# Second attention: rotations wait for the swap's read, the addition gates the swap, and the first half of pair 1's keys is swapped and added apart

### Which function is being tuned?

```python
def rope_rotate_k(k):
    ...
    neg_half = jnp.concatenate([-k_rope[..., half:], k_rope[..., :half]], axis=-1)
    k_rope = k_rope * cos + neg_half * sin
...
xn = layer_norm(x, gamma_x, beta_x)          # x: 8 x 1500 x 128, the context
ln = layer_norm(latents, gamma_l, beta_l)    # latents: 8 x 56 x 128
q = (ln @ Wq).reshape(b, m, h, d)            # 8 heads of 64
kv_x = xn @ Wkv
...
k_x = rope_rotate_k(k_x)
...                                          # keys of the latents are appended, unrotated
sim = jnp.einsum('bhid,bhjd->bhij', q, k)
attn = jax.nn.softmax(sim, axis=-1)
out = jnp.einsum('bhij,bhjd->bhid', attn, v)
```

### What does the change do?

A rotation of a pair's first piece waits until the swap of the pair two before it (which read the same `ux`) has landed, where it waited for that pair's addition. The issue of a swap waits for the addition that read the same `us`. In the first sequence, pair 1 is swapped in two halves of columns; the first half is added on VectorE. TensorE does two of four query projections and the keys K20 and K21 after the first scores, and VectorE rotates K20 and K21 after the first maximum.

```diff
--- before.py
+++ after.py
@@ -320,6 +320,7 @@
         st_step, xhi_done, xlo_done, sel_done = sem("st_step"), sem("xhi_done"), sem("xlo_done"), sem("sel_done")
         ring_full, rot_done = sem("ring_full"), sem("rot_done")
         add_done, merged, half_added = sem("add_done"), sem("merged"), sem("half_added")
+        us_half = sem("us_half")
         s_done, smax_done, exp1_done = sem("s_done"), sem("smax_done"), sem("exp1_done")
         t_full, t_free = sem("t_full"), sem("t_free")
         pvc_done, pxa_done = sem("pvc_done"), sem("pxa_done")
@@ -616,7 +617,8 @@
             def rotate_c(b, a, j):
                 cols_j = slice(j * NB, (j + 1) * NB)
                 if j == 0 and not (b.first and a < 2):
-                    dve.wait_ge(add_done, NP1 * b.n + a - 1)
+
+                    dve.wait_ge(us_in[a % 2], 4 * SEG * (2 * b.n + a // 2))
                 dve.wait_ge(ring_full, ring_at(b, f"K{a}{j}") + 1)
                 bank = ring_bank(b, f"K{a}{j}")[:, 0:NB]
 
@@ -712,11 +714,14 @@
 
             step(dve.tensor_scalar(nrm_t[:], banks[:, 5, 0:448], cols[:, 9:10], cols[:, 10:11], ALU.mult, ALU.add),
                  "nrm_t2")
-            for j in range(2):
-                rotate_c(first, 2, j)
+            dve.wait_ge(us_half, 4 * SEG)
+            dve.wait_ge(rot_done, NJ + 2)
+            dve.tensor_tensor(kr[0][:, 1, 0:HK], kr[0][:, 1, 0:HK], us[1][:, 0:HK], ALU.add).then_inc(half_added, 1)
             step(dve.tensor_copy(lat_split[0], nrm_t[:]))
             step(dve.tensor_tensor(lat_split[1], nrm_t[:], lat_split[0], ALU.subtract), "lat_split")
             max_c(first, 0)
+            for j in range(2):
+                rotate_c(first, 2, j)
             rotate_c(first, 2, 2)
             for j in range(NJ):
                 rotate_c(first, 3, j)
@@ -853,12 +858,28 @@
 
             def swap_halves(b, a):
 
-                sp.wait_ge(rot_done, NP1 * NJ * b.n + NJ * (a + 1))
-
-                for q in range(2 if b.first and a < 2 else 4):
-                    p = q ^ 1
-                    sp.dma_start(us[a % 2][32 * q:32 * q + 32, :], ux[a % 2][32 * p:32 * p + 32, :])\
-                      .then_inc(us_in[a % 2], SEG)
+                if b.first and a == 1:
+
+                    sp.wait_ge(rot_done, NJ + 2)
+                    for q in range(2):
+                        p = q ^ 1
+                        sp.dma_start(us[1][32 * q:32 * q + 32, 0:HK], ux[1][32 * p:32 * p + 32, 0:HK])\
+                          .then_inc(us_half, SEG)
+                    sp.wait_ge(rot_done, 2 * NJ)
+                    for q in range(2):
+                        p = q ^ 1
+                        sp.dma_start(us[1][32 * q:32 * q + 32, HK:S], ux[1][32 * p:32 * p + 32, HK:S])\
+                          .then_inc(us_in[1], SEG)
+                else:
+                    sp.wait_ge(rot_done, NP1 * NJ * b.n + NJ * (a + 1))
+                    if not (b.first and a < 2):
+
+                        sp.wait_ge(add_done, NP1 * b.n + a - 1)
+
+                    for q in range(2 if b.first and a == 0 else 4):
+                        p = q ^ 1
+                        sp.dma_start(us[a % 2][32 * q:32 * q + 32, :], ux[a % 2][32 * p:32 * p + 32, :])\
+                          .then_inc(us_in[a % 2], SEG)
 
             sp.wait_ge(misc_free, len(START) + len(USES) * (B - 3) + USES.index("T2") + 1)
             for b in (first, second):
@@ -1069,7 +1090,6 @@
             add_c(first, 0)
 
             pool.wait_ge(us_in[1], 4 * SEG)
-            pool.tensor_tensor(kr[0][:, 1, 0:HK], kr[0][:, 1, 0:HK], us[1][:, 0:HK], ALU.add).then_inc(half_added, 1)
             pool.tensor_tensor(kr[0][:, 1, HK:S], kr[0][:, 1, HK:S], us[1][:, HK:S], ALU.add).then_inc(add_done, 1)
 
             pool.wait_ge(pe_part, part["tok2"])
@@ -1378,12 +1398,13 @@
             keep_busy(4, 8)
             pe.wait_ge(vec, at_vec["nrm_t2"])
             pe.wait_ge(wb_in, 6 * SEG)
-            for a in range(NP1):
-                pe.matmul(hid_bank[a][:, 0:448], w1q_sb[:, a * D:(a + 1) * D], nrm_t[:],
-                          start=True, stop=True).then_inc(pe_part, 1)
-            for what in ("K20", "K21"):
-                prep_c(first, what)
-                keep_busy(5, 10)
+            def project_queries(pairs):
+                for a in pairs:
+                    pe.matmul(hid_bank[a][:, 0:448], w1q_sb[:, a * D:(a + 1) * D], nrm_t[:],
+                              start=True, stop=True).then_inc(pe_part, 1)
+
+            project_queries((0, 1))
+            keep_busy(5, 16)
 
             def latent_keys():
 
@@ -1489,9 +1510,12 @@
                     elif what[0] in "XK" and left:
                         prep_c(b.next(), what)
 
-            pe.wait_ge(b_act, NF + NP1)
-            keep_busy(5, 10)
+
+            pe.wait_ge(b_act, NF + 2)
             scores_c(first, 0)
+            project_queries((2, 3))
+            for what in ("K20", "K21"):
+                prep_c(first, what)
             latent_keys()
             for j in range(1, NJ):
                 prep_c(first, f"K3{j}")
@@ -1740,15 +1764,19 @@
                 act.wait_ge(pe_part, part[f"hid{f}"])
                 act.activation(hid[:, f, :], hid_bank[f][:, 0:448], ACT.Relu,
                                bias=cols[:, 3 + f:4 + f]).then_inc(b_act, 1)
-            def swap_rest(a):
-                act.wait_ge(rot_done, NJ * (a + 1))
-                for q in range(2, 4):
-                    p = q ^ 1
-                    act.dma_start(us[a][32 * q:32 * q + 32, :], ux[a][32 * p:32 * p + 32, :]).then_inc(us_in[a], SEG)
-
-            swap_rest(0)
+            act.wait_ge(rot_done, NJ)
+            for q in range(2, 4):
+                p = q ^ 1
+                act.dma_start(us[0][32 * q:32 * q + 32, :], ux[0][32 * p:32 * p + 32, :]).then_inc(us_in[0], SEG)
             xhat_c(Batch(0, 1), range(NC // 2, NC))
-            swap_rest(1)
+            act.wait_ge(rot_done, NJ + 2)
+            for q in range(2, 4):
+                p = q ^ 1
+                act.dma_start(us[1][32 * q:32 * q + 32, 0:HK], ux[1][32 * p:32 * p + 32, 0:HK]).then_inc(us_half, SEG)
+            act.wait_ge(rot_done, 2 * NJ)
+            for q in range(2, 4):
+                p = q ^ 1
+                act.dma_start(us[1][32 * q:32 * q + 32, HK:S], ux[1][32 * p:32 * p + 32, HK:S]).then_inc(us_in[1], SEG)
             for a in range(NP1):
                 act.wait_ge(pe_part, part[f"q1_{a}"])
                 act.activation(q1[:, a, :], hid_bank[a][:, 0:448], ACT.Copy, scale=DH1 ** -0.5).then_inc(b_act, 1)
```

### Where does the old version spend its time?

One profiled execution on the slowest core, in us unless ns is written; L12 is line 12 of the kernel. 1 busy time (PEld: TensorE's weight loads), 2 busy tenths in 40 slices (PEclk: granted clock), 3 DMA queues, 4 the chain that ended last, 5 costly groups with the idle time before them and its releaser, 6 DMA issues.

```text
span 624.8 us, 11524 instructions
## 1 busy us (share of the span) xinstructions
PE 557.3 (89%) x4367; PEld 362.2 (58%) x4367; DVE 472.6 (76%) x923; ACT 335.8 (54%) x655; POOL 401.2 (64%) x347
## 2 busy tenths in 40 slices
PE   8859999999899999698987998989899898989794
PEld 7436555655555554356644665757566575756573
DVE  4975989888989899987696885767688576768443
ACT  2515565565555655565156565566656556653440
POOL 5034565757565658643568969688796968779530
PEclk9979999999999999989999998989999898999998
DMA  3643503040404040104255442534444253343000
GB/s 115 144 119 79 145 38 101 26 111 14 120 6 125 3 122 1 51 3 140 58 142 121 107 116 75 142 80 125 99 108 117 75 141 81 76 99 94 8 0 16
DMA packets 20377, 52.20 MB, mean 84 GB/s; under 512 B 6167, under 2 KB 10072, under 8 KB 20258
## 3 DMA queue, kind: packets, MB, share of 16 engines
q1 hardware_dynamic: 19696, 50.56, 31.3%
q10 hardware_dynamic: 626, 0.90, 0.5%
HBM read 16.42 MB, written 0.23 MB: 27 GB/s over the span
## 4 chain that ended last, share of the span: by engine, by line
PE 62%; DVE 12%; POOL 9%; issue 8%; DMA 3%; SPq 3%; ACT 2%; POOLq 0%; DVEq 0%; ACTq 0%
PE banks L1454 9%; PE banks L1202 8%; PE banks L1164 7%; PE banks L1242 7%; POOL arena L997 5%; PE banks L1440 5%; PE banks L1186 5%; PE banks L1417 4%; PE banks L1145 4%; DVE arena L624 3%; PE banks L1148 3%; DVE arena L466 2%; PE banks L1142 2%; PE banks L1233 2%; PE banks L1172 1%
## 5 line engine op out<-in xcount | busy, mean ns | idle before, releaser
L624 DVE SCALAR_TENSOR_TENSOR arena<-banks,arena 128x500 f32<-128x500 f32 x192 | 129.8, 732 | 47.3 <-POOL arena L997 25.9
L466 DVE TENSOR_REDUCE arena<-banks 112x1 f32<-112x500 f32 x192 | 124.0, 674 | 30.3 <-PE banks L1164 29.5
L951 POOL TENSOR_TENSOR arena<-arena 125x896 f32<-125x896 f32 x48 | 100.6, 2095 | 35.0 <-ACT arena L1640 33.6
L997 POOL TENSOR_TENSOR arena<-arena 128x1500 f32<-128x1500 f32 x31 | 104.7, 3379 | 24.6 <-DMA arena<-arena 23.2
L1724 ACT ACTIVATE arena<-banks 125x448 f32<-125x448 f32 (+1 forms) x112 | 58.1, 519 | 101.4 <-PE banks L1440 99.7
L1640 ACT ACTIVATE arena<-banks 125x896 f32<-125x896 f32 x96 | 87.6, 914 | 14.1 <-PE banks L1186 13.2
L1454 PE MATMUL banks<-arena 125*128 125x224 f32 x360 | 91.3, 365 | 0.2 <-issue 0.2
L633 DVE TENSOR_REDUCE arena<-banks 120x2 f32<-120x1500 f32 (+1 forms) x32 | 56.9, 1778 | 28.0 <-PE banks L1417 22.4
L1242 PE MATMUL banks<-arena,wk_hi 128*128 128x500 f16 x192 | 57.8, 382 | 19.7 <-DVE arena L624 17.8
L1164 PE MATMUL banks<-arena 96*112 96x500 f16 x192 | 70.8, 399 | 1.5 <-DVE arena L466 0.9
L1440 PEld LDWEIGHTS banks<-ident,arena 120*125 120x125 f32 (+1 forms) x416 | 58.9, 187 | 22.1 <-issue 10.0
(11 more groups left out here) (200 smaller groups left out, 872.5 us busy)
## 6 DMA issues: line engine op xcount, KB each, us to landing
arena<-arena SPq DMA_DIRECT2D x124, 187.5 KB, 3.2
arena<-arena SPq DMA_DIRECT2D x96, 93.8 KB, 2.2
ctx_nat<-in_ctx SPq DMA_DIRECT2D x8, 672.0 KB
ctx_nat<-in_ctx SPq DMA_DIRECT2D x5, 750.0 KB
arena<-in_ctx SPq DMA_DIRECT2D x2, 750.0 KB
ctx_nat<-in_ctx SPq DMA_DIRECT2D x3, 250.0 KB
arena<-arena SPq DMA_DIRECT2D x2, 375.0 KB, 9.5
arena<-in_cos SPq DMA_DIRECT2D x1, 750.0 KB, 4.0
```

The costliest lines, as they stand in the source:

```text
L466: dve.tensor_reduce(max3[0:112, k // 3, k % 3:k % 3 + 1], bank[0:112, 0:NB], AX.X, ALU.max)\
L624: ins = dve.scalar_tensor_tensor(out=to, in0=bank, scalar=kb[:, a:a + 1], in1=table_j[:, cols_j], op0=ALU.add, op1=ALU.mult)
L951: pool.tensor_tensor(psum[0:KP], pt[0][0:KP] if k == 1 else psum[0:KP], pt[c % RING_P][0:KP], ALU.add).then_inc(pooled, 1)
L997: pool.tensor_tensor(kr[b.s][:, a, 0:S], kr[b.s][:, a, 0:S], us[a % 2], ALU.add)\
```

### What were the times without the change?

| | |
|---|---|
| time, median of 3 (lowest to highest) | 627.81 us (627.74 to 628.14) |
| the profiled execution: its time, its span | 626.65 us, 624.8 us |
| busy share of the span: PE, DVE, ACT, POOL | 89%, 76%, 54%, 64% |
| chain that ended last: PE, DVE, POOL, "issue", DMA | 62%, 12%, 9%, 8%, 3% |
| L624 DVE rotations, x192: busy, mean of one | 129.8 us, 732 ns |
| the same, idle before them, of which until POOL L997 | 47.3 us, 25.9 us |
| L997 POOL additions, x31: busy, mean of one | 104.7 us, 3379 ns |
| the same, idle before them, of which until a DMA | 24.6 us, 23.2 us |
| the first sequence's query projections (L1382, x8) | 3.27 us |
| the addition of its first half of pair 1 (L1072): start, us, idle before it until a DMA | 308.79, 1.78, 3.23 |

### What was expected?

TensorE was taken to set the pace in the second attention, stopping for VectorE's rotation once in each later sequence. 17.5 + 6 - 3 + 1.5 = 22 us, so 627.8 - 22 = 605.8 us; predicted 606 us, range 600 to 613.

### Faster or slower?

Run time went down by 3.1%.

With the change the kernel takes 609.2 us (median of 4, 607.21 to 609.48) against 627.97 us before (627.74 to 628.97): a ratio of 0.969, 95% interval 0.9656 to 0.9723. The profiled execution took 608.97 us and has a span of 606.9 us, against 626.65 us and 624.8 us. PE is busy for 91% of the span instead of 89%, POOL for 66% instead of 64%.

What follows compares the result with a forecast made beforehand.

Steps and rivals of the forecast that it cites:

- The stall of 17.5 us goes: Second attention, keys' matmuls of each later sequence: TensorE's wait for VectorE's rotation, 2.5 us, goes seven times, 17.5 us gained.
- The clock gives back 6 us: Behind those stalls: low granted clock costs some 1.5 us more; back in five sequences, 7.5 us, of which 6 counted.
- GpSimd becomes tight, a new stall of 0.4 us, seven times: First scores, wanted 2.5 + 1.5 us earlier, wait for GpSimd's additions: some 0.4 us in each of seven sequences, about 3 us lost.
- The start gains 1.5 us: Before the first scores: two of four query projections leave the way, half a swap is added ahead of time; 1.5 us gained.
- The way to slower: TensorE, denser, gets clock 0.88 over seven sequences: loses some 28 us against 22 gained, about 634 us; chance of slower 0.02.

### Why the prediction of 606 us held, and which term was off

The main cause of the measured outcome, 609.2 us for 628.0, is one wait in each later sequence. VectorE's rotation of pair 2 waited for GpSimd's addition of pair 0, which stood behind a gamma multiplication of 3.4 us; TensorE, which needs that rotation to get its PSUM bank back, stood still for 2.0 to 2.6 us, seven times, 17.5 us. The rotation needs only that the swap (the DMA that copies the sine products) has read the buffer, and the swap had been done by then: with the new wait the stall is gone. With the two waits changed and the start left alone the kernel took 610.4 us; with the whole change but the old wait at pair 2 it took 627.87 us, and the stall was back with 17.3 us in seven times.

**The stall of 17.5 us goes.** Right: the later trace has no wait of TensorE for a rotation in that stretch.

**The clock gives back 6 us.** Right in mechanism and near in size, the size partly by luck. In the kernel before the granted clock was 0.61 of full speed in the four microseconds behind one stall, that is, TensorE ran there partly at 1.2 GHz and partly at 2.4 GHz, and 1.00 behind another. It was low behind four of the seven stalls, where the forecast counted five, and these intervals were 1.4 to 1.7 us longer. Why it fell behind some stalls and not behind others as long, no run shows. Filling the stall with 2.56 us of idle work, with the wait left as it was, made all intervals 35.4 us and took the kernel from 627.62 to 620.73 us, that is 6.9 us (5.5 to 10.6 us by the interval). In the profiled execution of the kernel after, 1.6 us of this were lost again: the third of the four scores of the last sequence wait 2.06 us for an addition, and the granted clock behind that was 0.57, where it was 1.00 behind a wait of 2.35 us before. The Trainium skill, "TensorE: Matmul & The Clock Gate", section "HAM oscillation — how this bites in real kernels", describes a loop whose waits for data throw TensorE back to half its clock each time round; this case's traces agree in part, with 0.61 behind a stall and 1.00 once it is filled, but only four of seven stalls were followed by a low clock.

**GpSimd becomes tight, a new stall of 0.4 us, seven times.** The step was right and its size was not: this term was mis-sized. The scores now wait 0.98 us for the addition of pair 1, 6.6 us in seven times instead of 3. The prediction took the scores' lead of 3.6 us before the change and subtracted 2.5 us of stall and 1.5 us of clock. Measured from the first addition of a sequence, the scores started 10.41 us behind it before (374.78 to 385.19), and would start 5.92 us behind it now if nothing held them (373.33 to 380.23, less 0.98): they moved up by 4.5 us and not by 4.0. The stall of 2.58 us and the 1.5 us of clock make 4.1 of that. The last 0.4 us is there at full clock too: in the sequence whose first addition started at 448.77 the scores moved up by 3.0 us for a stall of 2.57. Most of it is a second, short wait of TensorE for the rotation, at the next piece of keys, seen at its weight load (PEld). Kernel before and, below it, kernel after at the same place:

```profile
453.60 0.60 PE L1242 MATMUL banks<-arena,wk_hi 128*128 128x500 f16 x2 [2.57 <-DVE arena L624]
454.89 0.11 PEld L1242 LDWEIGHTS banks<-arena,wk_hi 128*128 128x128 f16 x2 [0.45 <-DVE arena L624]
```

```profile
442.42 0.58 PE L1262 MATMUL banks<-arena,wk_hi 128*128 128x500 f16 x2
443.43 0.58 PE L1262 MATMUL banks<-arena,wk_hi 128*128 128x500 f16 x2
```

From one piece to the next it took 1.29 us and takes 1.01 us now, 0.3 us less. With the first stall filled by 11 matmuls the 1.29 us were still there (383.34 to 384.63), so this wait was the rotation's and not the clock's. The forecast listed only the long stall, and this short wait went with it. Meanwhile GpSimd's chain from TensorE's last sum, gamma 3.4 us, addition 3.4 us, addition 3.4 us, did not move. That this chain makes the new stall was tried: with the first addition ahead of gamma the seven stalls fell from 6.6 to 3.9 us, and the kernel took 602.0 us.

**The start gains 1.5 us.** Somewhat more in the trace: 2.3 us up to the first addition for the second sequence, and 1.3 us more just behind, by comparison with the kernel that had only the two waits changed. In the times it is not to be told from nothing: the start alone, with the stall back, gave a ratio of 0.9981 (0.9947 to 1.0016).

**The sum.** 22 us were forecast and 18.8 us measured (627.97 - 609.2), 3.2 us less. The larger new stall is not what is missing: the scores moved up by 0.4 us more in each sequence than forecast, and that ran into GpSimd's chain. In the six intervals that both traces show whole, the forecast's terms give some 18.5 us (14.9 us of stall and 4 x 1.5 us of clock, less 6 x 0.4 us of new stall), and 17.7 us were gained. The rest lies elsewhere. Behind the last first addition 2.2 us were due (a stall of 2.6 us less 0.4) and 0.5 us came, mainly because of the low clock at the last sequence's third scores. Ahead of the second attention the profiled execution of the kernel after was 2.6 us slower, which is not the change's doing. The start gave 0.8 us more than forecast. Together, 17.7 + 0.5 + 2.3 - 2.6 us make the 17.9 us between the two spans; the medians lie 0.9 us further apart.

**The way to slower.** It was that a TensorE without pauses would be granted less clock throughout, 0.88 in the example, a value that no row showed. The granted clock was 1.00 in all six intervals after the change, with TensorE busy for 32.5 of 33.5 us, so nothing of it came about.

### What carries over to other kernels?

Let a writer wait for the last read of its buffer and not for the work that comes after that read, and put the later work's wait on the engine or queue that reuses the other buffer. Ask how much idle time the freed engine gains on the next waits: when 2.5 us of stall and the clock behind it go, everything that stood 3.6 us early is late. A pause of TensorE of 2.5 us costs more than its length where the granted clock falls behind it, here behind four of seven; filling it with idle work is a quick test of how much.

### What did the runs show of the hardware?

Two VectorE operations at the start changed their durations though nothing in them changed. Ahead of the first maximum, VectorE splits the latents. VectorE in order of time, kernel before:

```profile
311.20 1.36 DVE L717 CAST arena<-nrm_t 128x448 f16<-128x448 f32 x1
312.60 1.57 DVE L718 TENSOR_TENSOR arena<-nrm_t,arena 128x448 f16<-128x448 f32 x1
```

and kernel after, with the half addition that the change moved to VectorE:

```profile
307.16 1.82 DVE L719 TENSOR_TENSOR arena<-arena 128x750 f32<-128x750 f32 x1 [0.36 <-DVE nrm_t L715]
308.90 0.38 DVE L720 CAST arena<-nrm_t 128x448 f16<-128x448 f32 x1
309.31 0.63 DVE L721 TENSOR_TENSOR arena<-nrm_t,arena 128x448 f16<-128x448 f32 x1
```

GpSimd in order of time, kernel before and, below it, kernel after:

```profile
310.52 1.79 POOL L1073 TENSOR_TENSOR arena<-arena 128x750 f32<-128x750 f32 x1
312.26 1.42 POOL L1076 TENSOR_TENSOR nrm<-nrm,rows 112x512 f32<-112x512 f32 x1
```

```profile
304.81 3.37 POOL L1018 TENSOR_TENSOR arena<-arena 128x1500 f32<-128x1500 f32 x1 [1.44 <-DVE nrm L428]
309.53 2.04 POOL L1093 TENSOR_TENSOR arena<-arena 128x750 f32<-128x750 f32 x1 [1.35 <-DMA arena<-arena]
```

The cast took 1.36 us while GpSimd was adding (310.52 to 312.31) and 0.38 us in a gap of GpSimd's work (308.18 to 309.53); the subtraction behind it took 1.57 us with GpSimd at work for nearly all of it, and 0.63 us where it began in that gap. GpSimd's half addition, in turn, took 2.04 us with VectorE's subtraction beside its start and 1.79 us before. The three VectorE operations that began beside a GpSimd instruction (the cast and the subtraction before, the half addition after) ended 0.25, 0.5 and 0.8 us behind the end of that instruction, as if each had mostly stood until then; no run here isolates it. The Trainium skill, "GPSIMD Engine Reference", section "Specifications", lists in its table that GpSimd's SBUF interfaces are shared with VectorE, with contention for VectorE operations with two SBUF inputs or in a mode that uses two ports. The durations of the cast and the subtraction in the two traces are in line with that; whether the cast ran in such a mode, they do not show. The half addition gained no speed by the move to VectorE: 1.82 us there, begun beside GpSimd's full addition, against 1.78 us on GpSimd before.
